# First query stack of the cross attention made on TensorE, its maxima begun amid the last expert, and six context blocks left for late

### Which function is being tuned?

```python
# layer 0, experts: top 2 of 8 routed ones, and 2 shared ones for every token
x = x + (u + h_shared + h_routed)
# layer 1, cross attention: 16 heads of 16, 4096 keys, masked softmax
q = layernorm(x)
Q = (q @ Wq + bq).reshape(Bc, Tq, H, HD).transpose(0, 2, 1, 3)
KV = (kv @ Wkv + bkv).reshape(Bc, Tk, 2, H, HD).transpose(2, 0, 3, 1, 4)
attn = jnp.einsum('bhqd,bhkd->bhqk', Q, K) * scale
attn = jnp.where(key_padding_mask[:, None, None, :], -jnp.inf, attn)
attn = jax.nn.softmax(attn, axis=-1)
out = jnp.einsum('bhqk,bhkd->bhqd', attn, V)
x = x + (out.transpose(0, 2, 1, 3).reshape(Bc, Tq, Dm) @ Wo + bo)
```

### What does the change do?

- The operand stack of group 0 is made on the chip without a DMA. VectorE builds a copy of the query weights whose columns already have the order of the stack (first_stack_columns, early on, in the weight area). The first two token tiles are normalised on their own and transposed; TensorE multiplies them by these columns; ScalarE writes a high and a low part, and VectorE joins them into the stack.
- The last shared expert has two PSUM banks in place of four, and its output tiles 4 to 7 alternate with the first four products of group 0. VectorE alternates adding a tile with taking a maximum. The other six tiles are normalised, transposed and projected between later products.
- Keys of group 0 are loaded once the routed blocks are out, and those of group 1 before the queries are stored.
- 26 context blocks run early in place of 24, and 6 late in place of 8 (24 late jobs). The first three late blocks are loaded when the hidden layer of the last expert is done, the other three by ScalarE's queue.
- The late values and parts lie in other areas; the room of the late context is now in the key buffer of group 2 in place of group 3, so keys of group 2 load after the last late job.
- Half of the rows of the first maxima is moved by ScalarE's queue, and ScalarE waits only for one buffer of value stores before the second pass.

```diff
-        EARLY = (B - 1) * NPB
+        EARLY = B * NPB - 6
         LATE_JOBS = [(n, part, i) for n in range(EARLY, len(proj_blocks)) for part in ("k", "v") for i in range(2)]
-        LATE_BESIDE = {0: 1, 1: 1, 2: 1, 3: 1}
-        LATE_PERIOD, LATE_IN_PERIOD = 9, (1, 3, 4, 6, 8)
+
+        LATE_FIRST, LATE_UNITS = 9, 28
+
+        def late_before(unit):
+
+            return LATE_FIRST + min(len(LATE_JOBS) - LATE_FIRST, (unit - 12) * (len(LATE_JOBS) - LATE_FIRST) // LATE_UNITS)
...
+            sp.wait_ge(s_w2, BLOCKS_OUT)
             sp.wait_ge(s_xz, 32)
-            load_block_of_context(EARLY)
             load_keys(0, 0)
             load_keys(0, 1)
             one_rows(0)
-            load_block_of_context(EARLY + 1)
-            load_block_of_context(EARLY + 2)
-            sp.wait_ge(s_init4, NBK)
-            sp.wait_ge(s_qxl, 1)
-            first_queries(sp, 0)
+            sp.wait_ge(s_hlo, HIDDEN_DONE)
+            for n in range(EARLY, EARLY + 3):
+                load_block_of_context(sp, n)
+            sp.wait_ge(s_x, 3 * T)
+            load_keys(1, 0)
+            load_keys(1, 1)
+            one_rows(1)
+            load_values(0)
...
+            max_rows(sp, 0, 0)
+            for n in range(EARLY + 4, len(proj_blocks)):
+                store_projection(n)
+            sp.wait_ge(s_vp, 2 * len(proj_blocks))
             load_keys(2, 0)
-            late(EARLY + 2)
             load_keys(2, 1)
-            late(EARLY + 3)
             load_queries(2)
             one_rows(2)
-            late(EARLY + 4)
-            late(EARLY + 5)
-            sp.wait_ge(s_mxt, 1)
-            max_rows(0)
-            late(EARLY + 6)
-            late(EARLY + 7)
-            context_stored(sp, len(proj_blocks))
             one_rows(3)
...
+            def last_expert_tile(t):
+                if t < 2:
+                    pe.wait_ge(s_gelu, HIDDEN_DONE)
+                else:
+                    pe.wait_ge(s_acc, 2 * T + t - 1)
+                out_tile(JOBS - 1, t, LAST_OUT[t % 2])
+
+            def turn_first_tiles():
+                norm3a.wait(pe, 2)
+                for k in range(KT):
+                    for t in range(2):
+                        last = pe.transpose(bank[0][:, (2 * k + t) * P:(2 * k + t + 1) * P], u[:, t, k * P:(k + 1) * P],
+                                            ident[:, :])
+                last.then_inc(s_tmm, 1)
+
+            def first_stack():
+                pe.wait_ge(s_tev, first_turn.ev + 1)
+                for p in range(2):
                     for k in range(KT):
...
-            units = [(0, i) for i in range(PAIRS)] + [(1, i) for i in range(AHEAD)]
-            for n, (g, i) in enumerate(units):
-                first_pass(g, i)
-                for j in range(late_before(n), late_before(n + 1)):
+                        last = pe.matmul(bank[1][:, p * S:(p + 1) * S], wq1[:, k, p, :], q1_xT[:, k, :],
+                                         start=(k == 0), stop=(k == KT - 1))
+                last.then_inc(s_qx, 1)
...
+            for t in range(3):
+                last_expert_tile(t)
+            turn_first_tiles()
+            last_expert_tile(3)
+            first_stack()
+            for t in range(4, T):
+                last_expert_tile(t)
+                first_pass(0, t - 4)
+            late_job(0)
+            first_pass(0, 4)
+            late_job(1)
+            first_pass(0, 5)
+            late_job(2)
+            late_job(3)
+            for i in range(2):
+                turn_queries(2 * i)
+                turn_queries(2 * i + 1)
+                first_pass(0, 6 + i)
+            late_job(4)
+            for job in range(4):
+                queries(job)
+                first_pass(0, 8 + job)
+                late_job(5 + job)
+            for unit in range(12, PAIRS + AHEAD):
+                first_pass(*divmod(unit, PAIRS))
+                for j in range(late_before(unit), late_before(unit + 1)):
                     late_job(j)
-            for j in range(late_before(len(units)), len(LATE_JOBS)):
-                late_job(j)
-            pe.wait_ge(s_qxl, 4)
             pe.wait_ge(s_ve, 2 * len(proj_blocks))
+            pe.wait_ge(s_qxl, 6)
...
+                if part == "k" and i == 0:
+                    if n + 1 < len(proj_blocks):
+                        ctx_high(n + 1)
+                    if n + 3 < len(proj_blocks):
+                        load_block_of_context(act, n + 3)
...
+            act_dev(act, norm3a, 0, 2)
+            act.wait_ge(s_tmm, first_turn.mm + 1)
+            act.activation(q1_xT.rearrange("p k n -> p (k n)"), bank[0], ACT.Copy).then_inc(s_tev, 1)
+            act.wait_ge(s_qx, 1)
+            for p in range(2):
+                src = bank[1][:, p * S:(p + 1) * S]
+                act.activation(q1_high[:, p, :], src, ACT.Identity, bias=q1_high_bias[:, p:p + 1]).then_inc(s_qxh, 1)
+                act.activation(q1_low[:, p, :], src, ACT.Identity, bias=q1_low_bias[:, p:p + 1],
+                               scale=q1_low_scale).then_inc(s_qxh, 1)
             ctx_high(EARLY)
+            act.wait_ge(s_vones, 4)
+            late_taken(0)
+            act_dev(act, norm3b, 2, T)
+            for j in range(1, 4):
+                late_taken(j)
...
+                if j == late_before(PAIRS + 3):
+                    act.wait_ge(s_mxt, 1)
+                    max_rows(act, 0, 1)
                 late_taken(j)
-            context_stored(act, len(proj_blocks))
+            act.wait_ge(s_vst[0], 64 * 8)
...
+            def first_stack_low():
+                for p in range(2):
+                    dve.wait_ge(s_qxh, 2 * p + 2)
+                    dve.scalar_tensor_tensor(out=qs[0][:, p, :], in0=q1_high[:, p, :], scalar=q1_sign,
+                                             in1=q1_low[:, p, :], op0=ALU.mult, op1=ALU.add).then_inc(s_qxl, 1)
...
-            for i in range(PAIRS):
+            add_experts(0)
+            add_experts(1)
+            x_stats(0)
+            x_stats(1)
+            dve_measure(dve, st, norm3a, 0, 2)
+            add_experts(2)
+            dve_rstd(dve, st, norm3a, 0, 2)
+            norm_tiles(0, 2)
+            add_experts(3)
+            x_stats(2)
+            first_stack_low()
+            for t in range(4, T):
+                add_experts(t)
+                x_stats(t - 1)
+                group_max(0, t - 4)
+            x_stats(T - 1)
+            dve_measure(dve, st, norm3b, 2, T)
+            group_max(0, 4)
+            dve_rstd(dve, st, norm3b, 2, T)
+            norm_tiles(2, T)
+            for i in range(5, 9):
+                group_max(0, i)
+            for job in range(4):
+                queries_low(job)
+                group_max(0, 9 + job)
+            for i in range(13, PAIRS):
```

More of the change, by code:

```diff
@@ L535, in build @@
         k_f_late = [o_room[:, 512 * i:512 * (i + 1)] for i in range(3)]
-        norm3 = Norm()
+        norm3a, norm3b = Norm(tiles=2), Norm(tiles=T - 2)
+        first_turn = Turn(u, [(q1_xT, None, None)], jobs=1)
         turn3 = Turn(u, [(xT, None, None)])
@@ L747, in head_rows, with max_rows, load_block_of_context @@
             return slice(HALF * e, HALF * e + n)
+        def max_rows(eng, g, e):
+            at = HALF * e + X_MAX
+            for b in range(P // 32):
+                dst = qs[g % NBK][at:at + 3, :, :].rearrange("i p (t b n) -> i (p t) b n", t=2, n=32)[:, :, b, :]
+                eng.dma_start(dst, prt_rows[32 * b + 12 * e:32 * b + 12 * e + 12, :]).then_inc(s_mrow, 16)
+        def load_block_of_context(eng, n):
+            b, c = proj_blocks[n]
+            if n >= 3:
+                eng.wait_ge(s_clo, n - 2)
+            eng.dma_start(cT_of(n), a["ctxT"][b].rearrange("(k p) n -> p k n", p=P)[:, :, c * 512:(c + 1) * 512])\
+                .then_inc(s_cT[n % 3], 16)
         def context_stored(eng, blocks=EARLY):
@@ L988, in _ @@
                     sp.wait_ge(s_pv, g * CH)
+                else:
+                    context_stored(sp, len(proj_blocks))
                 load_values(g + 1)
                 sp.wait_ge(s_mxt, g + 2)
-                max_rows(g + 1)
+                for e in range(2):
+                    max_rows(sp, g + 1, e)
             def self_io(sa, scr):
@@ L1294, in out_bank_free @@
                 last = n - 4
[L1295 to L1299, removed]
+                if last >= out_before(1):
+                    pe.wait_ge(s_yb, last + 1 - out_before(1))
                 elif last >= 0:
@@ L1308, in second_layer, with out_tile @@
                 for t in range(out_tiles(q)):
[L1309 to L1319, removed]
+                    out_bank_free(out_before(q) + t)
+                    out_tile(q, t, out_bank(out_before(q) + t))
+            def out_tile(q, t, to):
+                w_hi, w_lo = w_part[0][q % 2], w_part[1][q % 2]
+                pe.wait_ge(s_hlo, hidden_before(q) + (t // 4 + 1) * HM)
+                at = t * P if shared(q) else (q % 2) * BLK + t * P
+                for m in range(HM):
```

(83 more changed lines are left out.)

151 lines of the change are left out of this document (82 added, 69 removed).

### What did one profiled run look like?

How to read it: one execution, slowest core, us unless ns; L and a number is a source line. 1 busy time by engine, 2 the same in 40 slices (tenths; PEclk the granted TensorE clock), 3 DMA queues, 4 the chain that set the end, 5 groups by cost and what they waited for, 6 DMA issues and landing times.

```text
span 1881.2 us, 35079 instructions
## 1 busy us (share of the span) xinstructions
PE 1638.9 (87%) x14028; PEld 896.3 (48%) x14028; DVE 1347.8 (72%) x2072; ACT 1095.7 (58%) x1962; POOL 276.7 (15%) x250
## 2 busy tenths in 40 slices
PE   6988867997999999768999999999999678786876
PEld 4665655665578886433333333333333333462352
DVE  5333343383759897557999999999991688747768
ACT  4312112886548883347999999999999107421620
POOL 3323002895110003231000000000000000000000
PEclk9999979999789999888999999999999778896978
DMA  8224010887236762696355335433300081018000
GB/s 332 74 84 128 2 46 24 289 283 244 98 134 231 237 229 79 118 248 133 62 86 98 62 62 90 94 62 67 81 25 2 18 102 48 1 51 130 4 1 23
DMA packets 144752, 196.65 MB, mean 105 GB/s; under 512 B 34550, under 2 KB 109960, under 8 KB 140328
## 3 DMA queue, kind: packets, MB, share of 16 engines
q1 hardware_dynamic: 142668, 190.02, 39.2%
q0 software_dynamic: 1728, 4.33, 0.7%
q10 hardware_dynamic: 192, 0.05, 0.0%
HBM read 142.94 MB, written 51.00 MB: 103 GB/s over the span
## 4 chain that ended last, share of the span: by engine, by line
PE 43%; DVE 40%; POOL 4%; issue 4%; DMA 3%; ACT 3%; SPq 2%; DVEq 0%; ACTq 0%; POOLq 0%
DVE mx_part L2357 27%; PE bank L1274 6%; PE pair L1316 6%; DVE mx L2476 3%; PE bank L1127 2%; PE bank L1445 2%; POOL k_part L2708 2%; PE pair L1509 2%; PE bank L1171 2%; PE pair L1668 2%; PE bank L311 2%; POOL c_lo L2701 1%; PE bank L253 1%; PE bank L1459 1%; PE pair L1630 1%
## 5 line engine op out<-in xcount | busy, mean ns | idle before, releaser
L2357 DVE TENSOR_REDUCE mx_part<-pair 128x2 f32<-128x1024 f32 x512 | 583.9, 1214 | 34.9 <-PE pair L1431 32.8
L1886 ACT ACTIVATE pexp_all<-bank 128x512 f32<-128x512 f32 x1024 | 551.9, 595 | 36.0 <-PE bank L1459 22.6
L1445 PE MATMUL bank<-pexp_all,vst 128*17 128x256 f32 x4096 | 321.4, 386 | 5.9 <-issue 5.9
L1431 PE MATMUL pair<-kst,qs 49*128 49x512 f16 x1024 | 199.8, 388 | 13.9 <-DVE mx_part L2357 9.7
L1459 PE MATMUL bank<-qs,kst 52*128 52x256 f16 x2048 | 203.0, 271 | 6.4 <-ACT pexp_all L1886 6.3
L1431 PEld LDWEIGHTS pair<-kst,qs 49*128 49x128 f16 x1024 | 49.7, 93 | 231.5 <-DVE mx_part L2357 185.2
L1459 PEld LDWEIGHTS bank<-qs,kst 52*128 52x128 f16 x2048 | 120.6, 95 | 63.1 <-ACT pexp_all L1886 24.6
L1904 ACT ACTIVATE pexp_all<-bank 128x512 f32<-128x512 f32 x128 | 67.6, 595 | 116.9 <-PE bank L1572 116.6
L1445 PEld LDWEIGHTS bank<-pexp_all,vst 128*17 128x17 f32 x4096 | 68.6, 95 | 114.5 <-issue 105.1
L1804 ACT ACTIVATE hid_f<-bank,b 128x256 f32<-128x256 f32 (+1 forms) x152 | 78.7, 519 | 40.5 <-PE bank L1274 36.3
L1316 PE MATMUL pair<-w_hi,hid_hi 128*128 128x256 f16 x368 | 100.3, 273 | 1.4 <-DVE w_lo L2179 1.4
(11 more groups left out here) (366 smaller groups left out, 3099.7 us busy)
## 6 DMA issues: line engine op xcount, KB each, us to landing
w_f<-in_w_all SPq DMA_DIRECT2D x34, 1024.0 KB, 6.5
kst<-k_scr SPq DMA_DIRECT2D x192, 128.0 KB
vst<-v_scr SPq DMA_DIRECT2D x16, 1088.0 KB, 5.4
ctx_sb<-in_ctx SPq DMA_DIRECT2D x16, 1024.0 KB, 4.9
v_scr<-v_st SPq DMA_DIRECT2D x48, 272.0 KB, 3.3
cT<-in_ctxT SPq DMA_DIRECT2D x24, 512.0 KB, 5.5
k_scr<-k_part SPq DMA_DIRECT2D x96, 128.0 KB, 3.4
kst<-in_ctxT SPq DMA_DIRECT2D x8, 512.0 KB, 10.2
```

Source lines behind the costliest of these rows:

```text
L1431: last = pe.matmul(pair[n % 2][:, e * 512:(e + 1) * 512], qs[g % NBK][rws, p, qt * P:(qt + 1) * P], kst[g % NBK][rws, p, kb * 512:(kb + 1) ...
L1445: last = pe.matmul(bank[3][32 * h:32 * h + HV, 0:S], vst[g % 2][:, c, h * HV:(h + 1) * HV], unit_exp[n % NUE][:, p * S:(p + 1) * S], start ...
L1886: act.activation(unit_exp[n % NUE], bank[SCORE_BANKS[n % 3]], ACT.Exp, scale=SCALE).then_inc(s_exp, 1)
L2357: dve.tensor_reduce(mx_part[:, :, 2 * p + qt, kb], pair[n % 2][:, :].rearrange("p (e k) -> p e k", e=2), X_AXIS, ALU.max).then_inc(s_mx, 1)
```

### How fast was the old version?

| what | before |
|---|---|
| time, median of 3 runs | 1890.63 us (1886.94 to 1893.21) |
| profiled execution, its own time | 1882.98 us |
| its span | 1881.2 us |
| granted TensorE clock, mean | 0.934 |
| busy: PE, DVE, ACT, POOL | 87%, 72%, 58%, 15% |
| busy of 20 us, 800 to 820 us: PE, DVE, ACT | 7.13, 2.44, 4.56 us |
| busy of 20 us, 900 to 920 us: PE, DVE, ACT | 19.33, 19.92, 18.52 us |
| DMA share, 800 to 820 us | 1.05 |
| chain that ended last, by engine | PE 43%, DVE 40%, POOL 4%, issue 4%, DMA 3%, ACT 3% |

### What did the forecast say?

VectorE sets the pace from the first maxima to the end of the last first pass. 35 us gained, less 10.4 us for two early blocks and 2 us for weight columns, net about 22: 1869 us, range 1856 to 1883.

### Faster or slower?

Faster: a run takes 0.74% less time than it did.

The changed kernel takes 1875.28 us (median of 8 runs) against 1890.79 us for the kernel before (8 runs): ratio 0.9926, interval 0.9909 to 0.9943. That is 14 us faster (1890.79 x 0.0074); the two medians lie 15.5 us apart. One of the changed kernel's 8 runs was in a slower state (2679.66 us, granted clock 0.551), and the ratio and its interval leave it out. The profiled execution took 1875.18 us (span 1873.4).

The account below looks back on a forecast made before the run.

Parts of the forecast that it names:

- VectorE sets the pace, and what counts is when the maxima become steady: From the first maxima to the end of the last first pass: gapless maxima, about 1.15 us each, steady after 873.56 us before.
- The stretch shortens by 35 us, with 18 us of waits left in it: Up to the steady maxima: stream steady near 838 us instead of 873.6, including about 18 us of waits added by estimate.
- 17 + 5 + 3 + 54 = 79 us: VectorE work from 740.29 us: adding eight tiles 17, normalising 5, low query parts 3, 47 maxima 54 us.
- Behind the wait of 15.76 us stands the load of a late context block in a crowded queue: Among the first 47 maxima: one wait of 15.76 us, put down to a late context block's load in a crowded DMA queue.
- Further waits come at the start of the second pass, where ScalarE waited for the value stores: Start of the second pass: further waits within the 88.6 us that 54 us of maxima took before; no separate size given.
- The maxima begin amid the last expert: Last shared expert: the same 47 maxima begin amid it, part of the 35 us gain; no separate size given.
- Two early blocks cost 10.4 us: Early context stretch: two context blocks moved early lengthen the chain by 5.2 us each, 10.4 us together.
- The ordered weight columns may cost 2 us: Before the experts: building the ordered weight columns on VectorE may cost 2 us.
- The other side: keys of group 2 come too late: Late group 2 keys and coupled last expert stall maxima; gain shrinks, about 1897 us; chance 0.08 slower by over 0.3%.
- The net of 22 us: Whole kernel: about 22 us faster, from 35 us gained against 10.4 us for early blocks and 2 us for weight columns.

### Why was the prediction right in direction, and where its steps failed?

The measure below is the stretch from the arrival of the gathered expert rows to the point from which VectorE's row maxima of the attention scores follow each other steadily: 133.3 us before, 102.9 us after.

**The main cause.** The kernel became 14 us faster because the late context projections (those blocks of the context that are projected to keys and values beside the first maxima) no longer hold up these maxima. A late block is loaded, projected and stored, and each of these steps waited in SyncE's queue behind queries, keys and values of the attention, or held up ScalarE at the start of the second pass, which takes the exponentials; TensorE runs late jobs and products in one order, so VectorE got no products. With the old order of SyncE's queue put back alone the changed kernel took 1897.07 us, 23 us more, and VectorE's idle time after the first maximum rose from 11.6 to 34.4 us, about that of the kernel before (33.7). With only the late loads put back it took 1887.09 us, 11 us more. With only the old start of the second pass it took 1884.34 us, 8 us more. These prices don't add: each is the price of one wait while the others are gone, and the first is dear in this kernel, whose query stores begin 51.0 us after the gathered rows against 41.0 before. On the kernel before, moving the loads alone gave 1890.45 us, nothing; loads and order together 1886.05 us, 0.3%; loads, order and start 1880.26 us, 0.4%, 8 of the 14 us. The last two aren't told apart by their intervals. A fourth part is seen in the traces and was not tried alone: before, five late jobs ran in a row on TensorE ahead of the second pass and VectorE waited 5.84 us for them; every kernel with the old spacing of late jobs has this wait, and none with the new one.

**The stack that TensorE makes itself** (the query operand of the first products, in place of one moved by DMA) starts the maxima sooner, but what it nets stays open. VectorE's idle time until the first maximum fell from 19.5 to 5.9 us, while its work in the stretch grew by 5.4 us (80.0 to 85.4), 3.7 of them beside GpSimd (below) and 1.0 for joining the two parts of the stack. No run takes the stack out alone. A kernel with all the queue changes and no stack had a stretch 6.2 us longer than a like one with the stack (123.5 to 117.3), but it also had the old spacing of the late jobs, with its wait of 5.84 us. With the old queue order put back the stretch was 7.6 us shorter than before (125.7 to 133.3), but there too the spacing is the new one, and more besides.

**Step by step:**

- *VectorE sets the pace, and what counts is when the maxima become steady.* Right: the maxima take 1218 ns in the mean against 1214 before, and the gain is in the waits ahead of them (34.9 to 14.0 us over the whole kernel) and in the earlier first maximum.
- *The stretch shortens by 35 us, with 18 us of waits left in it.* It shortened by 30.4. The waits were 17.5 us (5.9 + 11.6), as estimated in sum; the estimate didn't say how much of it would come where. The term that was too small is the work: 17 + 5 + 3 + 54 = 79 us were counted, 85.4 were measured. Statistics and normalising took 10.2 us where 5 were counted. They had taken 7.3 us in the kernel before, and 2.4 us more went beside GpSimd (below). The adds took 15.4 us where 17 were counted, although one of them lost 1.4 us in the same way; joining the stack took 1.0 us and handovers too short to be listed as waits 1.4 us, and neither was counted.
- *Behind the wait of 15.76 us stands the load of a late context block in a crowded queue.* Right as a reading of that trace, where the load landed last (810.58); as the cause of the loss this step failed. With only the loads moved to ScalarE's queue the wait was 16.42 us and the kernel took 1890.45 us. A store of projected keys ended the wait, issued late by the same SyncE queue and 12.27 us in flight; before the change that store had landed 4.8 us ahead of the load. The queue was the place, but the load was one of two things in it that came late. That the change moves both, so that the forecast didn't suffer, was luck.
- *Further waits come at the start of the second pass, where ScalarE waited for the value stores.* Half right. A wait of 5.51 us there is this one, and with the old start put back alone the kernel took 8 us more. The other, 5.84 us, is TensorE's five late jobs in a row.
- *The maxima begin amid the last expert.* That earned nothing that shows: with the first four products and maxima behind the expert the kernel took 1870.67 us (ratio 0.9913, where the full change has 0.9926, and the intervals overlap). VectorE has the same work in either order.
- *Two early blocks cost 10.4 us.* Right to the tenth: 31.5 us for six blocks against 21.1 for four. That they are bought back wasn't in the sum: with eight late blocks the stretch was 14.4 us longer, and the kernel took the same time (1873.45 us).
- *The ordered weight columns may cost 2 us.* They cost nothing: VectorE spent 2.0 us on them (489.42 to 491.44), but off the chain that ended last. After the last early values the two kernels are 15.9 us apart (467.80 and 451.89), and still 16.0 us at 528.53, beyond the work on those columns.
- *The other side: keys of group 2 come too late.* It didn't happen: the last of them were issued at 865.2 us, and the maxima run without a wait after 865.75.

The net of 22 us became 14: 4.6 us less from the stretch (30.4 for 35), and 6.6 us that weren't in the sum, less the 2 us that the columns didn't cost; by that it would be 13. The 6.6 us are read from one pair of traces. Of them 1.3 are a longer wait for the gathered rows (3.34 us for 2.00); kernels with the keys of group 0 loaded early waited 2.81 to 4.10 us there, those without 2.00 to 2.05, and no run isolates this. In the routed experts 3.3 us were lost, about 2 of them in TensorE's waits of over 0.4 us for token blocks (3.5 us in all, 1.4 before). In the four traces whose kernels share the early part of the kernel before, these waits are 0.45 to 3.73 us, so a share of that may be spread between executions. The last 2.0 us lie after the stretch: 1009.2 to 1012.8 us in the kernels with 26 early blocks, 1007.1 to 1009.0 in those four. The cause of these stays open.

### What carries over to other kernels?

When a wait stands behind a transfer, list what lies ahead of it in the queue that issues it, and what else in the same queue the waiting engine will need next: moving one transfer away gained nothing here (1890.45 us), and in the changed kernel the order of the whole queue decided 23 us. Put what feeds the next piece of work ahead of transfers that themselves wait for data. Look for background work that a schedule leaves over and runs in one go: here five late jobs in a row were a wait of 5.84 us. Before work is moved ahead of a bottleneck engine's other work, ask if that engine is idle there: interleaving maxima with the last expert only changed the order in which a busy VectorE did the same things.

### What wasn't expected of the hardware

Small VectorE operations became long beside GpSimd. First VectorE, then GpSimd, of the changed kernel, in order of time:

```profile
768.02 0.16 DVE L224 TENSOR_TENSOR rtmp<-rtmp,var_eps 128x2 f32<-128x2 f32 x1
...
779.59 1.78 DVE L2445 TENSOR_TENSOR x<-x,u 128x256 f32<-128x256 f32 x1
...
784.23 0.42 DVE L2445 TENSOR_TENSOR x<-x,u 128x256 f32<-128x256 f32 x1
...
795.83 0.71 DVE L222 SCALAR_TENSOR_TENSOR rtmp<-rstd 128x6 f32<-128x6 f32 x1
796.58 1.08 DVE L224 TENSOR_TENSOR rtmp<-rtmp,var_eps 128x6 f32<-128x6 f32 x1
797.69 1.07 DVE L226 SCALAR_TENSOR_TENSOR rstd<-rtmp,rstd 128x6 f32<-128x6 f32 x1
798.80 2.03 DVE L2453 TENSOR_SCALAR u<-x,meanvar,rstd 128x256 f32<-128x256 f32 x6
```

```profile
778.69 2.39 POOL L2846 TENSOR_TENSOR kst<-kst 128x1024 f16<-128x1024 f32 x1 [20.95 <-ACT kst L1813]
...
794.40 2.12 POOL L2846 TENSOR_TENSOR pexp_all<-kst,pexp_all 128x1024 f16<-128x1024 f32 x1 [1.17 <-ACT pexp_all L1813]
796.48 2.27 POOL L2853 TENSOR_TENSOR k_part_late<-o_grp,k_part_late 128x512 f16<-128x512 f32 x2
```

The add takes 1.78 us where it otherwise takes 0.42; it began while GpSimd's operation ran and ended at 781.37, 0.3 us after that one's end (781.08). The 0.71 us operation ends at 796.54 with GpSimd's first (796.52), and the last of the three at 798.76 with its last (798.75). Together that is 3.7 us over the usual 0.42 and 0.16. With the first maxima put behind the expert, GpSimd's operations fell elsewhere and the second and third of the three took 0.17 us each. The Trainium skill, page "SBUF — State Buffer", section "Who interferes with whom", says that a VectorE instruction with two SBUF inputs contends with a GpSimd instruction that reads SBUF, because its second input comes through the shared read interface. The trace agrees: the four operations that grew have two SBUF inputs (the one that shows `rstd` alone reads it twice), and one with an input in PSUM beside one in SBUF kept its 0.42 us inside GpSimd's operation (`u<-bank,u`, at 779.13). Two inputs aren't the only case: with the first maxima put behind the expert a normalising TENSOR_SCALAR of 128x256 f32 with one tensor as input took 1.25 us for 0.41 beside GpSimd (795.80 to 797.05; GpSimd's operation 795.56 to 796.90).
